# Layer-1 depthwise convolution: from matmuls with tap diagonals to multiplications per channel on three other engines

## The chip, the cores and the metric

The kernel runs on one core of a Trainium2 chip. The metric is the device time of one execution in microseconds, the median over the runs. The profile is that of one execution, taken by the hardware profiler.

## What is computed

Two transformer blocks on 2 × 1024 tokens of 256 channels, with a context of 77 rows. Each block is a cross attention and a mixture of experts. The change lies in the last part, the experts of the second block (layer 1):

```python
x = hidden_states.reshape(T, Hd)
scores = jax.nn.sigmoid(x @ Wr)
_, idx = lax.top_k(scores + router_bias, TOP_K)
...
g = jnp.einsum('th,ehi->tei', x, Wg)
u = jnp.einsum('th,ehi->tei', x, Wu)
hid = jax.nn.silu(g) * u
mlp_out = jnp.einsum('tei,eih->teh', hid, Wd)
routed = jnp.einsum('te,teh->th', cw[:, :E_MLP], mlp_out)
routed = routed + cw[:, E_MLP:E_MLP + 1] * x
routed = routed + cw[:, E_MLP + 2:E_MLP + 3] * x
routed = routed + cw[:, E_MLP + 3:E_MLP + 4] * jax.nn.relu(x)
shared = lax.conv_general_dilated(hidden_states, conv_w, window_strides=(1,), padding=[(KC - 1, 0)], dimension_numbers=('NHC', 'HIO', 'NHC'), feature_group_count=Hd) + conv_b
return routed + SHARED_SCALE * shared
```

There are four expert MLPs of width 128. `shared` is a causal convolution along the tokens with four taps, each channel by itself: output channel c at token t is the sum over j of conv_w[j, c] times x[t + j - 3, c], plus conv_b[c].

## The kernel before

The kernel is one instruction stream for each engine, written out by hand; semaphores (`wait_ge`, `then_inc`) tie them together, and each engine runs its own stream strictly in the order written. Numbers in fp32 are kept as two parts, a rounded one ("h", type fp32r) and the remainder ("l"), so that each product is three matmuls (`RANDL`: hh, hl, lh).

In the last stage the normalised tokens lie transposed in `XT["h"]` and `XT["l"]`: channels on the 128 partitions (two halves, `NC = 2`), tokens along the row, with 4 zero columns ahead. The 2048 tokens are done in four groups of 512 (`GR`, index g), and each group by four experts (`EM`, index e); n = 4 g + e counts the 16 steps. For each n:

- TensorE, `gate_up(n)`: 12 matmuls of 512 columns into a gate and an up bank (two of each, used in turn).
- ScalarE: SiLU of the gate bank (`silu`), then, once VectorE has made `gated`, the rounded copy `gs["h"]`.
- VectorE, `gate(n)`: `gated` = silu × up bank. GpSimd: the remainder `gs["l"]` = gated − rounded (L1029).
- TensorE, `down1(n - 1)`, issued behind `gate_up(n)`: 12 matmuls of 256 columns into two down banks; its two halves wait until VectorE has emptied these banks of step n − 2 (`s_acc1`).
- VectorE, `add1(n - 1)`, issued behind `gate(n)`: four scalar_tensor_tensor of 256 columns (L1910) that weigh the down product with the router's R and add it to X. At the start of each group (e = 0) `own_terms(g)` comes between `gate(n)` and `add1(n - 1)`: one ReLU of 1024 columns (L1878), four multiply-adds of Y into X (L1880), four of reluY into X (L1884). All of these read and write SBUF only.

The convolution is done in steps e = 0 and 1, one channel half c each (i = 2 g + c). `conv(i)` multiplies diagonal matrices `diag` (128 × 128, a tap's weights on the diagonal) with shifted columns of XT: 4 taps × 3 = 12 matmuls of 512 columns into bank 7. ScalarE adds the bias on the way out (`convT`, L1273), TensorE transposes back into bank 6 in step e + 1 (`conv_turn`, L2441), and VectorE adds it to X (`add_conv`, L1894). Ahead of the loop VectorE makes the 16 diagonals (L1855 to L1860) and then the router's choice (L1863 to L1873); GpSimd splits the expert weights. SyncE writes each group's X out when its last `add1` is done.

## Time and profile before

| | us |
|---|---|
| median of 3 runs (lowest, highest) | 1799.57 (1798.77, 1810.02) |
| the profiled execution | 1798.19 |
| its span | 1796.4 |
| mean granted TensorE clock | 0.909 of full speed |
| TensorE busy | 1550.4 (86%) |
| VectorE busy | 1240.3 (69%) |
| GpSimd busy | 897.5 (50%) |
| ScalarE busy | 705.6 (39%) |

The span runs from the first to the last instruction of the trace; the execution's own time is 1.8 us longer. The shares are means over stages that differ. The stage of the change is the last 106 us, from 1690.3.

### The profile page before, as it was taken

Reading aid. Unit: us, or ns where it says so; the run is one execution under the profiler, and the core shown is the slowest. Engines: PE = TensorE matmul, PEld = TensorE weight load, DVE = VectorE, ACT = ScalarE, POOL = GpSimd, SP = SyncE. Lnnn points to the kernel's source line nnn. Section 1 sums busy time; section 2 is a strip of 40 time slices with the busy share of each in tenths; the row PEclk is TensorE's granted clock in tenths of the full one; section 3 lists DMA queues with packets and bytes.
Section 4 is the critical chain, followed back from the end, with each engine's and each line's share of the span. In section 5 each row is a group of like instructions: output and inputs, shape, how many; then the busy total and the mean of one; then the engine's idle time right before and its main releaser. Section 6 shows DMA issues by size and latency. Waiting matters only on the chain.

```text
span 1796.4 us, 44900 instructions
## 1 busy us (share of the span) xinstructions
PE 1550.4 (86%) x18034; PEld 1274.2 (71%) x18034; DVE 1240.3 (69%) x2496; ACT 705.6 (39%) x1312; POOL 897.5 (50%) x861
## 2 busy tenths in 40 slices
PE   1889999999998999999999985399988846798798
PEld 0677788778777778777877764399977824475587
DVE  8757777777777577787777786244488566455765
ACT  1334444444443444444444432155544404232122
POOL 4246566656564356565556561477555606221322
PEclk9999999999999999999999997699999965655699
DMA  9125333433342233344244416587766480700101
GB/s 218 37 59 129 84 84 103 121 92 78 100 122 65 69 83 86 100 124 98 71 108 116 101 40 235 189 265 267 256 239 205 154 137 2 119 2 1 36 12 36
DMA packets 83376, 199.60 MB, mean 111 GB/s; under 512 B 17739, under 2 KB 40835, under 8 KB 82788
## 3 DMA queue, kind: packets, MB, share of 16 engines
q1 hardware_dynamic: 79428, 186.47, 38.8%
q0 software_dynamic: 3744, 10.26, 1.5%
q8 instruction: 146, 2.39, 0.5%
q14 instruction: 58, 0.48, 0.1%
HBM read 104.46 MB, written 39.72 MB: 80 GB/s over the span
## 4 chain that ended last, share of the span: by engine, by line
PE 52%; DVE 21%; POOL 6%; ACT 6%; DMA 5%; issue 5%; DVEq 1%; ACTq 0%; SPq 0%; POOLq 0%
PE ps L1933 20%; PE ps L2032 10%; PE ps L1966 6%; PE ps L2012 6%; PE ps L2013 5%; DVE PR L1426 3%; DMA latf<-wexp 3%; POOL PR L869 3%; ACT hf L1184 2%; DVE hf L1618 2%; ACT hs_h L1186 2%; DVE mxs L1360 2%; POOL wst L881 2%; PE ps L2310 2%; DMA QS<-NM 1%
## 5 line engine op out<-in xcount | busy, mean ns | idle before, releaser
L869 POOL TENSOR_TENSOR PR<-PT 128x512 f16<-128x512 f32 (+1 forms) x416 | 441.3, 1071 | 422.9 <-ACT PT L1092 422.2
L1092 ACT ACTIVATE PT<-ps 128x512 f32<-128x512 f32 (+1 forms) x576 | 323.8, 596 | 366.2 <-PE ps L2013 366.0
L2032 PE MATMUL ps<-V_h,PT 128*128 128x65 f16 (+1 forms) x2304 | 324.6, 197 | 26.7 <-DVE PR L1426 21.0
L2032 PE MATMUL ps<-V_l,PT 128*128 128x65 f16 (+1 forms) x2304 | 320.1, 195 | 0.0
L2032 PE MATMUL ps<-V_l,PR 128*128 128x65 f16 (+1 forms) x2304 | 318.3, 194 | 0.0
L2032 PE MATMUL ps<-V_h,PR 128*128 128x65 f16 (+1 forms) x2304 | 317.9, 194 | 0.0
L2032 PEld LDWEIGHTS ps<-V_h,PT 128*128 128x128 bf16 (+1 forms) x2304 | 226.7, 98 | 121.7 <-issue 48.0
L1360 DVE TENSOR_REDUCE mxs<-ps 128x1 f32<-128x736 f32 x256 | 234.8, 917 | 48.7 <-PE ps L1966 48.7
L2012 PE MATMUL ps<-QA,KA 128*128 128x512 f32 (+1 forms) x576 | 247.8, 430 | 5.6 <-DMA QB<-maxT 4.9
L2013 PE MATMUL ps<-QB,KB 65*128 65x512 f32 (+1 forms) x576 | 231.2, 401 | 0.0
L2032 PEld LDWEIGHTS ps<-V_l,PT 128*128 128x128 bf16 (+1 forms) x2304 | 228.7, 99 | 0.6
L2032 PEld LDWEIGHTS ps<-V_h,PR 128*128 128x128 f16 (+1 forms) x2304 | 227.5, 99 | 0.0
L2032 PEld LDWEIGHTS ps<-V_l,PR 128*128 128x128 f16 (+1 forms) x2304 | 226.1, 98 | 0.0
L1966 PE MATMUL ps<-KA,QA 128*128 128x368 f32 x768 | 197.9, 349 | 29.7 <-issue 17.7
L1358 DVE TENSOR_REDUCE mxs<-ps 128x1 f32<-128x368 f32 x256 | 136.9, 535 | 52.5 <-PE ps L1966 52.5
L1966 PEld LDWEIGHTS ps<-KA,QA 128*128 128x128 f32 x768 | 126.6, 189 | 49.7 <-issue 24.0
L1426 DVE TENSOR_TENSOR PR<-PT 128x512 f16<-128x512 f32 (+1 forms) x160 | 148.9, 946 | 10.6 <-ACT PT L1092 9.5
L936 POOL TENSOR_TENSOR hs_l<-hf,hs_h 128x512 f16<-128x512 f32 x92 | 110.7, 1208 | 61.6 <-ACT hs_h L1186 61.0
L1933 PE MATMUL ps<-xsp_h,wup 128*128 128x128 f16 x1472 | 132.8, 221 | 2.5 <-DVE xsp_l L1607 2.5
L2218 PE MATMUL ps<-wdn,hs_h 128*128 x736 | 123.9, 273 | 9.0 <-POOL hs_l L936 8.9
L1933 PE MATMUL ps<-xsp_l,wup 128*128 128x128 f16 x736 | 127.5, 221 | 0.0
L2012 PEld LDWEIGHTS ps<-QA,KA 128*128 128x128 f32 (+1 forms) x576 | 107.7, 187 | 26.7 <-issue 8.6
(353 smaller groups left out, 3631.0 us busy)
## 6 DMA issues: line engine op xcount, KB each, us to landing
wup<-wsplit SPq DMA_DIRECT2D x46, 1024.0 KB, 5.2
QA<-Q_h SPq DMA_DIRECT2D x64, 256.0 KB, 4.6
latf<-wexp SPq DMA_DIRECT2D x32, 512.0 KB, 4.2
wsplit<-wst SPq DMA_DIRECT2D x32, 512.0 KB, 2.9
KA<-K_h SPq DMA_DIRECT2D x32, 275.5 KB, 3.1
KA<-K_l SPq DMA_DIRECT2D x32, 275.5 KB, 4.0
KB<-K_h SPq DMA_DIRECT2D x32, 275.5 KB, 5.4
QB<-Q_l SPq DMA_DIRECT2D x32, 256.0 KB, 5.6
```

The source lines that it names most:

```text
L869: nc.gpsimd.tensor_tensor(PR[0:m, s % RING, :], PT[0:m, s % RING, :], upper(s)[0:m], ALU.subtract).then_inc(s_rem_pool, 1)
L936: nc.gpsimd.tensor_tensor(hs["l"][:, j % 2, cols], hf[:, n % 3, :], hs["h"][:, j % 2, cols], ALU.subtract).then_inc(s_hlo, 1)
L1092: nc.scalar.activation(PT[0:m, s % RING, :], score_banks[s % 2][0:m], ACT.Exp, scale=HD ** -0.5).then_inc(s_exp, 1)
L1358: nc.vector.tensor_reduce(mxs[:, 0, t:t + 1], ps[:, 2, 0:MAXW], AX.X, ALU.max).then_inc(s_mxfree, 1)
L1360: nc.vector.tensor_reduce(mxs[:, 1, t:t + 1], ps[:, pair:pair + 2, 0:MAXW], AX.XY, ALU.max).then_inc(s_mxfree, 1)
L1426: nc.vector.tensor_tensor(PR[0:m, r % RING, :], PT[0:m, r % RING, :], upper(r)[0:m], ALU.subtract).then_inc(s_rem_dve, 1)
L1933: mm = nc.tensor.matmul(o, l, r, start=(k == 0), stop=(k == n - 1), **kw)
L1966: mm = nc.tensor.matmul(ps[:, 2 + i + (2 if two and a == 1 and t % 2 == 1 else 0), 0:MAXW], q, KA[h][:, MAXC[i]:MAXC[i] + MAXW], start=Tru ...
L2012: nc.tensor.matmul(o, KA[h][:, k], QA[h][:, q], start=True, stop=False)
L2013: nc.tensor.matmul(o, KB[h][0:HD + 1, k], QB[h][0:HD + 1, q], start=False, stop=True) \
L2032: mm = nc.tensor.matmul(pv_bank[:, q, :], p, v, start=(kt == 0 and q == 0 and k == 0), stop=(kt == KT - 1 and k == 3), skip_group_check=True)
L2218: mm = nc.tensor.matmul(out_banks[j % 2], hs[a][:, j % 2, f * P:f * P + P], down_weights(j, f // 4, b, slice(f % 4 * D, f % 4 * D + D)), s ...
```

## The change

The convolution leaves TensorE. There are no diagonals any more. Per group g:

- GpSimd joins the two parts of XT for one channel half into `xf` (`join_tokens`, 515 columns), once for c = 0 ahead of the remainder of step e = 0, once for c = 1 ahead of that of step e = 1.
- ScalarE makes the last tap with the bias for both halves into `convT` (steps e = 0 and 1), and in step e = 0 also the other three taps of half 0 as three products `taps`.
- GpSimd adds these three to `convT[:, 0]` (`taps_even`), behind the remainder of step e = 1.
- VectorE does the other three taps of half 1 by itself (`taps_odd`: three multiply-adds on `convT[:, 1]`), in step e = 2 behind `gate`.
- TensorE's transposes (`conv_turn`) and VectorE's `add_conv` move from the steps e = 1, 2 to e = 2, 3.

```diff
-            dve.wait_ge(s_in3, 16 * 4)
-            link(dve, nc.vector.tensor_copy(cwh[:], cw[:, 0, :]))
...
-                    ins = nc.vector.tensor_scalar(diag[u][:, k, :], ident[:], src, None, ALU.mult)
-            ins.then_inc(s_w3d, 1)
...
+            def join_tokens(g, c):
+                i = NC * g + c
+                if g >= 1:
+                    pool.wait_ge(s_convc, (TAPS + 1) * (g - 1) + (TAPS if c == 0 else TAPS + 1))
+                    if c == 0:
+                        pool.wait_ge(s_cvp, 3 * g)
+                    else:
+                        pool.wait_ge(s_cvv, g)
+                first = PAD - (TAPS - 1) + HALF * (g % 2)
+                cols = slice(first, first + TAPS - 1 + HALF)
+                nc.gpsimd.tensor_tensor(xf[:, i % 2], XT["h"][:, c, g // 2, cols].bitcast(F32),
+                                        XT["l"][:, c, g // 2, cols].bitcast(F32), ALU.add).then_inc(s_conv, 1)
+
+            def taps_even(g):
+                for j in range(TAPS - 1):
+                    pool.wait_ge(s_convc, (TAPS + 1) * g + j + 2)
+                    if j > 0:
+                        pool.wait_ge(s_cvp, 3 * g + j)
+                    nc.gpsimd.tensor_tensor(convT[:, 0], convT[:, 0], taps[:, j], ALU.add).then_inc(s_cvp, 1)
+
+            pool.wait_ge(s_tfree, 3 * XJ)
             for n in range(GR * EM):
+                g, e = divmod(n, EM)
+                if e < NC:
+                    join_tokens(g, e)
                 pool.wait_ge(s_ghi, n + 1)
                 nc.gpsimd.tensor_tensor(gs["l"][:, n % 3], gated[:, n % 2], gs["h"][:, n % 3].bitcast(F32),
                                         ALU.subtract).then_inc(s_glo, 1)
+                if e == 1:
+                    taps_even(g)
...
-                    nc.scalar.activation(convT[:, i % 2], ps[:, 7, :], ACT.Identity, bias=cb[:, e:e + 1]).then_inc(s_convc, 1)
+                    if n == 0:
+                        act.wait_ge(s_in3, 16 * 4)
+                    j = (TAPS - 1) * NC + e
+                    nc.scalar.activation(convT[:, i % 2], xf[:, i % 2, TAPS - 1:], ACT.Identity, bias=cb[:, e:e + 1],
+                                         scale=cw[:, j:j + 1]).then_inc(s_convc, 1)
+                    if e == 0:
+                        if g >= 1:
+                            act.wait_ge(s_cvp, 3 * g)
+                        for j in range(TAPS - 1):
+                            nc.scalar.activation(taps[:, j], xf[:, 0, j:j + HALF], ACT.Identity,
+                                                 scale=cw[:, j * NC:j * NC + 1]).then_inc(s_convc, 1)
...
+            def taps_odd(g):
+                dve.wait_ge(s_convc, (TAPS + 1) * (g + 1))
+                for j in range(TAPS - 1):
+                    k = j * NC + 1
+                    ins = nc.vector.scalar_tensor_tensor(out=convT[:, 1], in0=xf[:, 1, j:j + HALF], scalar=cw[:, k:k + 1],
+                                                         in1=convT[:, 1], op0=ALU.mult, op1=ALU.add)
+                    if j < TAPS - 2:
+                        link(dve, ins)
+                ins.then_inc(s_cvv, 1)
...
-                if 1 <= n % EM <= NC:
-                    add_conv(NC * (n // EM) + n % EM - 1)
+                if n % EM == 2:
+                    taps_odd(n // EM)
+                if n % EM >= 2:
+                    add_conv(NC * (n // EM) + n % EM - 2)
...
+            def conv_turn(i):
                 g, c = divmod(i, NC)
-                if i >= 1:
-                    pe.wait_ge(s_convc, i)
...
-            def conv_turn(i):
-                pe.wait_ge(s_convc, i + 1)
+                if c == 0:
+                    pe.wait_ge(s_cvp, 3 * g + 3)
+                else:
+                    pe.wait_ge(s_cvv, g + 1)
...
-                if n == 0:
-                    pe.wait_ge(s_w3d, 1)
-                if e < NC:
-                    conv(NC * g + e)
-                if 1 <= e <= NC:
-                    conv_turn(NC * g + e - 1)
+                if e >= 2:
+                    conv_turn(NC * g + e - 2)
```

Elsewhere two pairs of semaphores are merged into `s_bounds` and `s_bound`, which counts on where it counted before; no instruction moves by it.

The order of TensorE's instructions at the first transposes of a group. Before, the last matmuls of the convolution (`diag`), then the transposes, then the down product:

```order
L1933 MATMUL ps<-XT_h,diag_h 128x512
L1933 MATMUL ps<-XT_h,diag_l 128x512
L1933 MATMUL ps<-XT_l,diag_h 128x512
L2441 MATMUL ps<-ident,convT 128x128 [waits convolution_bank_free,convolution_copied]
L2441 MATMUL ps<-ident,convT 128x128 x3
L1933 MATMUL ps<-wd_h,g_h 128x256 [waits layer1_down_added,gated_lo_ready]
```

And in the changed kernel, the same place in step e = 2, behind the third expert's gate and up products (`wgu`):

```order
L1971 MATMUL ps<-XT_l,wgu_h 128x512
L1971 MATMUL ps<-XT_h,wgu_l 128x512
L2474 MATMUL ps<-ident,convT 128x128 [waits convolution_bank_free,convolution_taps_by_gpsimd]
L2474 MATMUL ps<-ident,convT 128x128 x3
L1971 MATMUL ps<-wd_h,g_h 128x256 [waits layer1_down_added,gated_lo_ready]
```

The convolution's matmuls are gone, and the transposes wait for GpSimd's additions.

GpSimd before, from the weight splits to the end of the program; the 16 remainders are all that it does in the loop:

```order
L892 TENSOR_TENSOR wgu_h<-wgu_raw,zeros 128x2048 [waits layer1_experts_loaded]
L894 TENSOR_TENSOR wgu_l<-wgu_raw,wgu_h 128x2048 [waits layer1_expert_weights_split]
L892 TENSOR_TENSOR wd_h<-wd_raw,zeros 128x1024
L894 TENSOR_TENSOR wd_l<-wd_raw,wd_h 128x1024 [waits layer1_expert_weights_split]
L1029 TENSOR_TENSOR g_l<-gated,g_h 128x512 [waits gated_hi_ready] x16
```

And in the changed kernel, one group (the second) of the loop:

```order
L1034 TENSOR_TENSOR xf<-XT_h,XT_l 128x515 [waits convolution_taps_by_gpsimd,convolution_last_tap_done]
L1050 TENSOR_TENSOR g_l<-gated,g_h 128x512 [waits gated_hi_ready]
L1034 TENSOR_TENSOR xf<-XT_h,XT_l 128x515 [waits convolution_taps_by_vector,convolution_last_tap_done]
L1050 TENSOR_TENSOR g_l<-gated,g_h 128x512 [waits gated_hi_ready]
L1042 TENSOR_TENSOR convT<-convT,taps 128x512 [waits convolution_last_tap_done]
L1042 TENSOR_TENSOR convT<-convT,taps 128x512 [waits convolution_taps_by_gpsimd,convolution_last_tap_done] x2
L1050 TENSOR_TENSOR g_l<-gated,g_h 128x512 [waits gated_hi_ready] x2
```

Two joins and three additions have come between the four remainders of a group.

## Rows read from the trace of the kernel before

**Rows 1.** The page: span, and busy time of each engine.

```profile
span 1796.4 us, 44900 instructions
...
PE 1550.4 (86%) x18034; PEld 1274.2 (71%) x18034; DVE 1240.3 (69%) x2496; ACT 705.6 (39%) x1312; POOL 897.5 (50%) x861
```

**Rows 2.** Stretches: busy time (and instructions) of each engine, granted clock, DMA.

```profile
core 0: us, PE busy (x) PEld busy (x) DVE busy (x) ACT busy (x) POOL busy (x), PEclk, DMA share, GB/s
1645.00:1654.00 9.00, 9.00 (x33) 7.21 (x33) 0.69 (x1) 0.00 (x0) 0.00 (x0) 0.50 0.00 0
1698.90:1702.40 3.50, 0.00 (x0) 0.00 (x0) 3.26 (x10) 1.25 (x3) 0.55 (x1) 1.00 0.00 0
1702.40:1705.70 3.30, 3.29 (x8) 2.64 (x9) 3.27 (x7) 0.45 (x1) 0.97 (x1) 0.51 0.00 0
...
1717.60:1740.90 23.30, 23.30 (x130) 20.01 (x129) 15.55 (x32) 6.26 (x10) 5.41 (x4) 1.00 0.07 23
1740.90:1764.20 23.30, 23.30 (x130) 20.02 (x129) 15.56 (x32) 6.26 (x10) 5.40 (x4) 1.00 0.07 23
```

**Rows 3.** The chain that ended last, 1679 to 1754: start, us, what.

```profile
1679.94 1.32 DVE cwh L1855
...
1692.66 0.15 DVE logits L1863
...
1700.43 0.70 DVE gated L1902
...
1707.02 0.44 PE ps L2441 x4
...
1730.34 0.44 PE ps L2441 x4
...
1753.68 0.44 PE ps L2441 x4
```

**Rows 4.** TensorE in order of time: first matmul of each product, 1717 to 1725.

```profile
1717.60 0.39 PE L1933 MATMUL ps<-XT_h,wgu_h 128*128 128x512 f32 x1
...
1720.39 0.40 PE L1933 MATMUL ps<-XT_h,diag_h 128*128 128x512 f32 x1
...
1723.18 0.28 PE L1933 MATMUL ps<-wd_h,g_h 128*128 128x256 f32 x1
...
1724.61 0.39 PE L1933 MATMUL ps<-XT_h,wgu_h 128*128 128x512 f32 x1
```

**Rows 5.** ScalarE in order of time: router exponentials, then a SiLU and a rounding.

```profile
1690.05 0.28 ACT L1256 ACTIVATE logits<-ps 128x128 f32<-128x128 f32 x1 [1.24 <-PE ps L2148]
...
1720.59 0.60 ACT L1262 ACTIVATE silu<-ps 128x512 f32<-128x512 f32 x1 [2.19 <-PE ps L1933]
1722.00 0.62 ACT L1266 CAST g_h<-gated 128x512 fp32r<-128x512 f32 x1 [0.81 <-DVE gated L1902]
```

**Rows 6.** VectorE in order of time from the second group's start.

```profile
1721.88 0.69 DVE L1878 TENSOR_SCALAR reluY<-Y 128x1024 f32<-128x1024 f32 x1
1722.60 2.71 DVE L1880 SCALAR_TENSOR_TENSOR X<-Y,rw,X 128x256 f32<-128x256 f32 x4
1725.35 1.67 DVE L1884 SCALAR_TENSOR_TENSOR X<-reluY,R,X 128x256 f32<-128x256 f32 x4
1727.06 1.66 DVE L1910 SCALAR_TENSOR_TENSOR X<-ps,R,X 128x256 f32<-128x256 f32 x4
1728.75 0.69 DVE L1902 TENSOR_TENSOR gated<-silu,ps 128x512 f32<-128x512 f32 x1
```

**Rows 7.** GpSimd in order of time: the remainder of the same group's first step.

```profile
1722.70 1.54 POOL L1029 TENSOR_TENSOR g_l<-gated,g_h 128x512 fp32r<-128x512 f32 x1 [2.92 <-ACT g_h L1266]
```

**Rows 8.** Lines L1880 and L1029: duration in ns, min/median/max.

```profile
L1880 DVE SCALAR_TENSOR_TENSOR X<-Y,rw,X x16: 471/478/1517, 1701.8 to 1771.5; 128x256 f32<-128x256 f32 x16
...
L1029 POOL TENSOR_TENSOR g_l<-gated,g_h x16: 1262/1293/1545, 1701.9 to 1788.5; 128x512 fp32r<-128x512 f32 x16
```

**Rows 9.** TensorE at the end: the last gate/up pair ends where this starts.

```profile
1786.19 0.28 PE L1933 MATMUL ps<-wd_h,g_h 128*128 128x256 f32 x1
```

More of the change, by code:

```diff
@@ L265, in program @@
         wds = {k: sb3("wd_" + k, [P, EM, D], F32R) for k in "hl"}
-        cw = sb3("cw", [P, 2, TAPS * NC])
-        cwh = sb3("cwh", [P, TAPS * NC], F32R)
-        diag = {k: sb3("diag_" + k, [P, TAPS * NC, P], F32R) for k in "hl"}
+        cw = sb3("cw", [P, TAPS * NC])
+        xf = sb3("xf", [P, 2, TAPS - 1 + HALF])
+        taps = sb3("taps", [P, TAPS - 1, HALF])
         cb = sb3("cb", [P, NC])
@@ L387, in program @@
         s_w3 = sem("layer1_expert_weights_split")
-        s_conv = sem("convolution_bank_full")
-        s_convc = sem("convolution_copied")
+        s_conv = sem("convolution_tokens_joined")
+        s_convc = sem("convolution_last_tap_done")
+        s_cvp, s_cvv = sem("convolution_taps_by_gpsimd"), sem("convolution_taps_by_vector")
         s_convt = sem("convolution_transposed")
@@ L805, in _ @@
             sp.wait_ge(s_a1e, OUT_JOB + 4 * GR)
-            for dst, src in ((wgu_raw[:], wgu), (wd_raw[:], wd), (cw[:, 0, :], convw), (cb[:], convb)):
+            for dst, src in ((wgu_raw[:], wgu), (wd_raw[:], wd), (cw[:], convw), (cb[:], convb)):
                 sp.dma_start(dst, src).then_inc(s_in3, 16)
@@ L913, in _ @@
             rstds(pool, TB, TB)
-            pool.wait_ge(s_wb, 1)
-            nc.gpsimd.partition_all_reduce(wscale[:, 4:8], wscale[:, 0:4], P, RMAX).then_inc(s_wbr, 1)
+            pool.wait_ge(s_bounds, 2)
+            nc.gpsimd.partition_all_reduce(wscale[:, 4:8], wscale[:, 0:4], P, RMAX).then_inc(s_bound, 1)
             def scatter_tokens(t, k):
@@ L1003, in add_group @@
                 nc.gpsimd.tensor_tensor(xs, xs, ys, ALU.add).then_inc(s_res, 1)
-            pool.wait_ge(s_vb, 1)
-            nc.gpsimd.partition_all_reduce(vb[:, 1:2], vb[:, 0:1], P, RMAX).then_inc(s_vbr, 1)
+            pool.wait_ge(s_bounds, 3)
+            nc.gpsimd.partition_all_reduce(vb[:, 1:2], vb[:, 0:1], P, RMAX).then_inc(s_bound, 1)
             for k in range(K1S):
@@ L1532, in _ @@
             nc.vector.tensor_reduce(wscale[:, 2:3], flat(b1r), AX.X, ALU.max, apply_absolute_value=True)
-            nc.vector.memset(wscale[:, 3:4], 0.0).then_inc(s_wb, 1)
-            dve.wait_ge(s_wbr, 1)
+            nc.vector.memset(wscale[:, 3:4], 0.0).then_inc(s_bounds, 1)
+            dve.wait_ge(s_bound, 2)
             link(dve, nc.vector.scalar_tensor_tensor(out=wscale[:, 8:9], in0=wscale[:, 4:5], scalar=2.0 * D, in1=wscale[:, 6:7],
@@ L1778, in _ @@
                     nc.vector.tensor_reduce(vb[0:S, 0:1], V1f[0:S].rearrange("p b h d -> p (b h d)"), AX.X, ALU.max,
[L1779 removed]
+                                            apply_absolute_value=True).then_inc(s_bounds, 1)
                 if i == VS_AFTER:
[L1781 removed]
+                    dve.wait_ge(s_bound, 3)
                     link(dve, nc.vector.tensor_scalar(vs1[:, 2:3], vb[:, 1:2], 1e-30, None, ALU.max))
@@ L1854, in _ @@
             dve.wait_ge(s_in3, 16 * 4)
-            link(dve, nc.vector.tensor_copy(cwh[:], cw[:, 0, :]))
-            link(dve, nc.vector.tensor_tensor(cw[:, 1, :], cw[:, 0, :], cwh[:].bitcast(F32), ALU.subtract))
-            for k in range(TAPS * NC):
-                for i, u in enumerate("hl"):
-                    src = cwh[:, k:k + 1].bitcast(F32) if u == "h" else cw[:, 1, k:k + 1]
-                    ins = nc.vector.tensor_scalar(diag[u][:, k, :], ident[:], src, None, ALU.mult)
-            ins.then_inc(s_w3d, 1)
             dve.wait_ge(s_rexp, 2)
@@ L2423, in down1 @@
                 return mm
-            def conv(i):
+            def conv_turn(i):
                 g, c = divmod(i, NC)
-                if i >= 1:
-                    pe.wait_ge(s_convc, i)
-                first = PAD - (TAPS - 1) + HALF * (g % 2)
-                product(ps[:, 7, :], [(diag[v][:, j * NC + c, :], XT[u][:, c, g // 2, first + j:first + j + HALF])
-                                      for j in range(TAPS) for u, v in RANDL]).then_inc(s_conv, 1)
-            def conv_turn(i):
-                pe.wait_ge(s_convc, i + 1)
+                if c == 0:
+                    pe.wait_ge(s_cvp, 3 * g + 3)
+                else:
+                    pe.wait_ge(s_cvv, g + 1)
                 if i == 0:
```

6 lines of the change are left out of this document (removed).

## The prediction

> **What bounds the kernel now.** I read the page's first part for the span: 1796.4 us, TensorE busy 86% of it [rows 1]. The change touches only the last stage, the layer-1 experts, so the question is what ends last there. The views by stretch answer it: from 1717.60 to 1764.20 TensorE is busy 23.30 of every 23.30 us, VectorE 15.6, ScalarE 6.3, GpSimd 5.4, and the granted clock is 1.00 [rows 2]. In the chain that ended last the transposes of the convolution (L2441) come back every 23.3 us (1707.02, 1730.34, 1753.68), with only TensorE between them [rows 3]. So one group of 512 tokens costs 23.3 us, and TensorE is the bound of the stage.
>
> TensorE's timeline gives the pieces [rows 4]: a gate/up pair of 12 matmuls takes 2.79 us (1717.60 to 1720.39), a convolution of 12 as much (to 1723.18), a down product 1.43 (to 1724.61), a transpose turn 0.44 [rows 3]. Check: 4 × 2.79 + 4 × 1.43 + 2 × 2.79 + 2 × 0.44 = 23.3.
>
> **Removed.** 96 convolution matmuls, 2 × 2.79 = 5.6 us of TensorE per group. What is left for TensorE is 17.8 us per group. Also removed are the tap diagonals on VectorE, 1679.94 to 1692.66 in the chain [rows 3]. They do not free 12.7 us: the router logic behind them waits for ScalarE's exponentials, which end at 1690.33 [rows 5]. So the first gate multiplication comes at 1700.43 − 2.3 = 1698.1.
>
> **Added, and where it queues.** ScalarE gets 3 more multiplications and a base term from SBUF in place of one from PSUM, about 0.7 each as its 512-column rows of 0.60 and 0.62 suggest [rows 5]. They sit in front of the second SiLU of a group, which VectorE doesn't want for another 5 us, so they cost nothing; without that cover they would cost 2.1 us a group. VectorE gets 3 multiply-adds of 512 columns. The trace has none of that size with both tensors in SBUF; between the 256-column one (0.48) [rows 8] and twice that, I take 0.75. They add 2.3 us to 15.6, so VectorE's work alone becomes 17.9 us, as much as TensorE's. GpSimd gets 2 joins and 3 additions, each like the remainder at L1029 (1.26 at least, 1.29 median, 1.55 at most) [rows 8]: 6.5 us on top of 5.4. By sums nobody needs 23.3 us any more. By order they do.
>
> **The new chain.** TensorE's queue now waits, behind the gate/up pair of each group's third expert and ahead of the transposes, for GpSimd's third addition; the down product and everything after it queue behind that wait. GpSimd's additions stand behind the remainder of the second expert; this waits for ScalarE's rounding, that for the second gate multiplication, and that stands on VectorE behind own_terms and the down additions of the last expert of the group before. Before, all this was hidden, since TensorE had a convolution to do at that point. I follow one group from the end of its first gate/up pair (1720.39 before):
> - SiLU and first gate multiplication: 1720.39 to 1721.88 [rows 4, 6], 1.49.
> - own_terms: 1721.88 to 1727.06 [rows 6], 5.18. I add 1.3 for a second port wait (below): 6.48.
> - four down additions 1.69 (1727.06 to 1728.75), second gate multiplication 0.69 [rows 6].
> - rounding on ScalarE 0.62 and 0.03 of hand-over [rows 5]: 0.65. Remainder on GpSimd 1.29 and 0.08: 1.37 [rows 8].
> - three additions on GpSimd, each waiting for the one before: 3 × 1.32 = 3.95, and 0.75 for one port wait: 4.7.
> - transposes 0.44, down 1.43, gate/up 2.79, transposes 0.44, down 1.43, next group's gate/up 2.79: 9.32.
>
> Sum 1.49 + 6.48 + 1.69 + 0.69 + 0.65 + 1.37 + 4.7 + 9.32 = 26.4 us against 23.3: **3.1 us more per group**, twice (groups 2 and 3 of four).
>
> Last group: down to its last gate/up pair the chain is 26.4 − 0.44 − 1.43 − 2.79 = 21.7. Before, that pair ended at 1786.19 [rows 9], 19.2 after 1720.39 + 2 × 23.3 = 1767.0. The tail behind it (10.2 us to the span's end) stays. So 2.5 more. First group: from the gate multiplication at 1698.1 the same chain, with 0.6 in place of 1.49, less the down additions, which now stand behind the second gate multiplication: 26.4 − 1.49 + 0.6 − 1.69 = 23.8, so 1721.9. Before, after 3.5 us without matmuls, the clock was at its lower level (0.51 granted, 1.2 GHz) from 1702.40 to 1705.70 for 8 matmuls [rows 2], 0.41 us each instead of 0.233: 1.5 us. Here TensorE idles some 5 us at the same place, and again before the transposes, so I charge 1.5: 1723.4 against 1720.4, 3.0 more, the 2.3 already in it.
>
> Total 3.0 + 3.1 + 3.1 + 2.5 = **11.7 us**. The profiled execution took 1798.19, so 1809.9 by its measure; the median of the runs shown is 1.4 above it, so 1811.
>
> **The port waits.** The four multiply-adds of L1880 read two tensors in SBUF and run against GpSimd's remainder. Twelve of sixteen take 0.48, one in each group up to 1.52, while that remainder runs (1722.70 for 1.54) [rows 7, 8]; the same kind of instruction at L1884, with GpSimd idle, needs 1.67 for four [rows 6]. So one such meeting costs VectorE 1.04 us. The change puts a join right behind that remainder, inside own_terms: a second meeting, 1.3. The three new multiply-adds (two tensors in SBUF each) meet the three GpSimd additions: at least one of these waits a full 0.75. That is 2.05 of the 3.1; without it the sum is +3.7 in all, 1803; if every addition and every join takes the 1.55 maximum and one more addition waits, a group costs 2 us more: 1819.
> The Trainium skill has a rule here (SBUF — State Buffer, section "Who interferes with whom"): a VectorE instruction with two SBUF inputs and a GpSimd instruction that reads SBUF exclude each other for a whole instruction, and whoever comes first holds the port. By that rule the sum goes to the 1811 side, without it to the 1803 side. The 1.52 us row agrees with it.
>
> **Rivals.**
> *The clock stays low (slower).* TensorE idles about 4.5 us before the first down product of each group and about 4 before the transposes. In the trace, 3.5 us without matmuls ended at half clock [rows 2]. If the low level lasts over the last part of the chain, its two gate/up pairs take 12 × 0.41 = 4.9 each and the two down products 12 × 0.273 = 3.3 each (33 such matmuls in 9.00 us at 0.50) [rows 2], against 2.79 and 1.43: 8 us per group, 24 in three groups and 4 in the last, less the 1.5 charged: 1837. Against it: the low level after 1702.40 lasted only 3.3 us of dense matmuls, and if the clock falls at the first gap, the work up to the second (4.2 us, 8.2 at low clock) fits nearly whole into the 7.4 us from the start of the second gate multiplication to the transposes. It makes the change slower by over 1% (18 us) as soon as it costs over 6.3 us in all, 1.6 per group, which is one such low stretch on the path in each group.
> The Trainium skill warns of this (TensorE: Matmul & The Clock Gate, "Why this matters for your kernels"): idle gaps between bursts put the clock back to its low level. By that rule this rival comes true in part; the row after 1702.40 agrees.
> *No port waits.* The chain as it stands with the costs of before: 1803. Against it: the L1880 row.
> *TensorE stays the bound (faster).* If the GpSimd additions were done before TensorE gets to the transposes, a group would cost 18 us: 3 × 5.3 saved, 2.3 at the start and 2.8 for the convolution on the path there: 1779. Against it: by the order in each queue the additions cannot begin before the second remainder.
> *The change does nothing:* excluded, the built kernel's order lacks the 96 matmuls.
>
> **How the numbers follow.** Forecast with port waits 0.60, around 1811 (1803 to 1820); clock low 0.18 (1820 to 1838); no port waits 0.19 (1799 to 1804); TensorE bound 0.03. The range 1801 to 1829 leaves out the last, the upper half of the clock rival and the lowest of the no-wait case, under 2 in 10. A measurement of this kernel tells about 1%, 18 us. Slower by more: the clock rival and the top of the forecast, 0.26. Faster by more: 0.03. Within: 0.71.
>
> **What would show it.** In the profile after: the transposes of a group's first convolution half come every 26 us instead of 23.3; TensorE waits twice per group, once on VectorE's down additions and once on GpSimd (about 4 us each); own_terms takes 6.5 instead of 5.2, with two long instructions among its first four; granted clock mostly 1.00 but with falls. I am wrong if TensorE has no wait on GpSimd at the transposes, if own_terms is unchanged, or if the clock is low for most of the stage.

## The result, and the profile after

The changed kernel takes 1811.5 us (median), the kernel before 1800.0 in the runs beside it: ratio 1.0056, 95% interval 1.0044 to 1.0068. One of its 20 executions took 2881.4 us, for a reason that no run shows, and is left out of the ratio; the others took 1807.8 to 1816.3. The prediction was 1811. The profiled execution took 1810.84.

First the page of the changed kernel: span, and busy time of each engine. In all such lines PE is TensorE (PEld its weight loads), DVE VectorE, ACT ScalarE and POOL GpSimd; L and a number is a line of the kernel.

```profile
span 1809.1 us, 44750 instructions
...
PE 1545.4 (85%) x17938; PEld 1268.3 (70%) x17938; DVE 1243.9 (69%) x2490; ACT 713.0 (39%) x1324; POOL 925.9 (51%) x881
```

The shares hardly differ from [rows 1]; the 96 matmuls are gone from the count, and yet TensorE is only 5 us less busy. In the stage itself it is 12.0 us less (95.7 before, 83.7 now), where 96 matmuls of 0.233 us make 22.4: some of the rest ran at the lower clock. Ahead of the stage, where nothing of TensorE's was changed, it is 6.9 us busier in this execution. The whole span says little about the stage, then: of the 12.7 us between the two spans 2.6 lie ahead of it. So I measure the **stage** from the end of the router's exponentials on ScalarE (1692.69 + 0.28 here, 1690.33 before) to the span's end: 116.1 us against 106.1. I cut it at the start of each group's ReLU on VectorE (L1904; 1701.62, 1727.30, 1752.83 and 1779.39): "first" is from the exponentials to the second group's ReLU, then two middle groups, then the last.

| | first | 2nd | 3rd | last | stage |
|---|---|---|---|---|---|
| before | 31.6 | 23.3 | 23.3 | 27.9 | 106.1 |
| after | 34.3 | 25.5 | 26.6 | 29.7 | 116.1 |
| forecast difference | 3.0 | 3.1 | 3.1 | 2.5 | 11.7 |
| measured difference | 2.8 | 2.2 | 3.2 | 1.8 | 10.1 |

Stretches of the changed kernel: the two middle groups, then parts of them. The columns are busy time and instructions of each engine (TensorE, its weight loads, VectorE, ScalarE, GpSimd), the granted clock, and the DMA engines' share and GB/s.

```profile
1727.30:1752.83 25.53, 19.64 (x106) 16.67 (x106) 19.89 (x36) 8.03 (x13) 11.88 (x9) 0.93 0.06 21
1752.83:1779.39 26.56, 21.35 (x106) 17.59 (x106) 19.98 (x35) 8.03 (x13) 11.90 (x9) 0.87 0.06 20
1731.00:1734.50 3.50, 0.00 (x0) 0.00 (x1) 3.43 (x9) 0.08 (x1) 0.09 (x1) 1.00 0.00 0
1735.00:1738.50 3.50, 3.50 (x16) 3.11 (x15) 2.52 (x6) 1.33 (x2) 1.88 (x2) 0.53 0.44 150
1759.50:1765.00 5.50, 4.95 (x18) 4.50 (x19) 3.63 (x9) 1.33 (x2) 2.72 (x3) 0.50 0.28 95
```

In [rows 2] TensorE was busy for all of the 23.30 us. Now nobody is busy for all of the 25.53: TensorE 19.6, VectorE 19.9, GpSimd 11.9. The group lasts longer than any engine's work, which is what a chain through several engines looks like. The third row is TensorE idle, the fourth the low clock behind it. TensorE's two waits of the group, in order of time (in brackets: idle before, and what ended it):

```profile
1734.53 0.36 PE L1971 MATMUL ps<-wd_h,g_h 128*128 128x256 f32 x1 [4.36 <-DVE X L1946]
1742.03 0.66 PE L2474 MATMUL ps<-ident,convT 128*128 128x128 f32 x4 [1.53 <-POOL convT L1042]
```

And the chain that ended last, through the second group (start, us, what):

```profile
1726.70 0.69 DVE gated L1938
1727.39 0.61 DVE reluY L1904
...
1728.03 3.75 DVE X L1906 x4
...
1732.20 1.28 DVE X L1910 x3
...
1735.20 0.70 DVE gated L1938
...
1735.92 0.63 ACT g_h L1289
...
1736.62 1.29 POOL g_l L1050
1737.90 1.24 POOL convT L1042
...
1739.28 1.29 POOL convT L1042
...
1740.71 1.28 POOL convT L1042
...
1742.03 0.66 PE ps L2474 x4
1742.68 4.18 PE ps L1971 x24
```

Read it beside the prediction's list: own_terms to the first down addition 6.2 (forecast 6.48), down additions 1.69, second gate multiplication, rounding and remainder 2.70 together (2.71), three additions 4.13 (4.7), then 10.8 to the next group's ReLU (9.32 + 1.49). In [rows 3] the transposes had only TensorE ahead of them; here GpSimd stands there, with VectorE in front of it.

The lines that are new or changed: duration in ns, min/median/max.

```profile
L1906 DVE SCALAR_TENSOR_TENSOR X<-Y,rw,X x16: 471/990/1526, 1702.3 to 1783.4; 128x256 f32<-128x256 f32 x16
...
L1910 DVE SCALAR_TENSOR_TENSOR X<-reluY,R,X x16: 476/479/485, 1706.1 to 1785.1; 128x256 f32<-128x256 f32 x16
...
L1928 DVE SCALAR_TENSOR_TENSOR convT<-xf,cw,convT x12: 744/858/1877, 1711.3 to 1796.6; 128x512 f32<-128x512 f32 x12
...
L1042 POOL TENSOR_TENSOR convT<-convT,taps x12: 1264/1280/1527, 1710.5 to 1792.8; 128x512 f32<-128x512 f32 x12
...
L1034 POOL TENSOR_TENSOR xf<-XT_h,XT_l x8: 1283/1384/1477, 1693.3 to 1781.7; 128x515 f32<-128x515 f32 x8
```

L1906 is the L1880 of [rows 8]: its minimum is the same 471, its median went from 478 to 990, while L1910 (the L1884 of [rows 6]), with no GpSimd work beside it, stayed at 480.

### The profile page after: what moved, and what is told of

It is laid out like the page before. It is cut to its first block, busy times and chain, and to the rows that moved or that the text cites. A ratio compares the mean times of both kernels' runs of the same rounds, so it can differ in the third digit from the quotient of the medians.

```text
span 1809.1 us, 44750 instructions
## 1 busy us (share of the span) xinstructions
PE 1545.4 (85%) x17938; PEld 1268.3 (70%) x17938; DVE 1243.9 (69%) x2490; ACT 713.0 (39%) x1324; POOL 925.9 (51%) x881
## 4 chain that ended last, share of the span: by engine, by line
PE 48%; DVE 21%; POOL 8%; ACT 6%; issue 6%; DMA 5%; DVEq 1%; ACTq 0%; SPq 0%; POOLq 0%
PE ps L1971 17%; PE ps L2070 9%; PE ps L2004 5%; PE ps L2050 5%; PE ps L2051 5%; DMA latf<-wexp 4%; POOL PR L866 3%; DVE PR L1459 3%; ACT hf L1207 2%; POOL wst L878 2%; DVE hf L1651 2%; ACT hs_h L1209 2%; DVE mxs L1393 2%; PE ps L2348 2%; DVE wtmp L1487 1%
## 5 line engine op out<-in xcount | busy, mean ns | idle before, releaser
L2070 PE MATMUL ps<-V_h,PT 128*128 128x65 f16 (+1 forms) x2304 | 325.0, 197 | 25.8 <-DVE PR L1459 20.1
L2070 PEld LDWEIGHTS ps<-V_h,PT 128*128 128x128 bf16 (+1 forms) x2304 | 226.9, 98 | 120.6 <-issue 47.9
```

The source lines that it names most:

```text
L2070: mm = nc.tensor.matmul(pv_bank[:, q, :], p, v, start=(kt == 0 and q == 0 and k == 0), stop=(kt == KT - 1 and k == 3), skip_group_check=True)
```

## The experiments

Each run was timed in turns with the kernel before, as the result was. The ratio is that of all these executions to those of the kernel before and its interval; it is not exactly the quotient of the two medians (1.0063 for the result, where the ratio is 1.0056). The stages are read from the profile, which is of one execution for each run. All of them in one table (us):

| run | median | ratio, 95% interval | first | 2nd | 3rd | last | stage |
|---|---|---|---|---|---|---|---|
| 1 additions early | 1817.0 | 1.0082, 1.0060 to 1.0103 | 31.8 | 28.8 | 28.1 | 33.5 | 122.2 |
| 2 joins early | 1805.9 | 1.0033, 1.0013 to 1.0053 | 33.5 | 26.3 | 24.6 | 29.7 | 114.1 |
| 3 dead matmuls, e = 0 and 1 | 1815.0 | 1.0065, 1.0040 to 1.0090 | 35.0 | 27.1 | 27.1 | 31.3 | 120.6 |
| 4 half 1's sum in PSUM | 1810.0 | 1.0039, 1.0023 to 1.0055 | 34.7 | 25.5 | 25.6 | 29.7 | 115.5 |
| 5 own_terms split | 1804.5 | 1.0013, 0.9997 to 1.0029 | 34.1 | 24.3 | 26.2 | 28.5 | 113.0 |
| 6 no additions | 1807.0 | 1.0027, 1.0010 to 1.0045 | 30.1 | 26.4 | 25.2 | 30.5 | 112.2 |
| 7 half 0 on TensorE | 1797.1 | 0.9975, 0.9961 to 0.9989 | 31.7 | 22.2 | 22.2 | 26.3 | 102.4 |
| 8 runs 2, 4 and 5 together | 1805.4 | 1.0030, 1.0012 to 1.0047 | 30.8 | 25.9 | 24.9 | 30.2 | 111.8 |
| 9 as 7, reluY terms later | 1795.2 | 0.9974, 0.9958 to 0.9990 | 30.1 | 22.0 | 22.0 | 27.7 | 101.7 |
| 10 both waits filled | 1808.8 | 1.0056, 1.0033 to 1.0079 | 35.4 | 25.8 | 26.0 | 30.0 | 117.2 |
| 11 as 8, both waits filled | 1801.7 | 1.0004, 0.9986 to 1.0023 | 33.0 | 23.3 | 24.9 | 27.5 | 108.6 |
| 12 before, own_terms split | 1801.9 | 1.0006, 0.9990 to 1.0023 | 33.5 | 23.3 | 23.3 | 28.6 | 108.7 |

The first part varies by itself: run 12 has the same instructions as the kernel before up to the first group's ReLU, and this came 11.9 us behind the exponentials instead of 10.7. So the middle groups carry the readings, and differences of the stage under some 2 us decide nothing. Nor is the profiled execution the median one: that of run 2 took 1813.9 us, 8.0 above its median, run 5's was 3.9 above, those of runs 9 and 11 4.1 and 3.7 below. Much of that lies ahead of the stage: the exponentials end anywhere from 1687.1 (run 10) to 1698.1 (run 2).

### Does GpSimd's work hold VectorE up? (runs 1, 2 and 4)

Run 1 puts the three additions ahead of the second remainder:

```diff
+                if e == 1:
+                    taps_even(g)
                 pool.wait_ge(s_ghi, n + 1)
                 nc.gpsimd.tensor_tensor(gs["l"][:, n % 3], gated[:, n % 2], gs["h"][:, n % 3].bitcast(F32),
                                         ALU.subtract).then_inc(s_glo, 1)
-                if e == 1:
-                    taps_even(g)
```

> Only GpSimd's order changes: the three additions of half 0 come ahead of the remainder of step e = 1 instead of behind it, so TensorE's transposes no longer wait for them. Measure: the last stage, from the end of the router exponentials on ScalarE to the span's end: 106.1 us before, 116.1 in the changed kernel. Port theory (mine): the additions now fall into own_terms, whose second four multiply-adds (L1910) also read two tensors in SBUF; three of these wait a whole addition each, own_terms grows from 6.1 to 8 or 9 us, against 1.5 us of wait saved at the transposes: a group takes 26 to 27.5 us instead of 25.5, the stage 118 to 122. Rival, only the order in the queues matters and the ports don't: own_terms stays at 6.1, the wait at the transposes goes, a group takes 24 us, the stage 110 to 112.

No wait of TensorE on the additions was left, and the stage became 6 us longer. The periods of 28.8 and 28.1 are longer even than the 26 to 27.5 expected. The two lines of own_terms in run 1:

```profile
L1906 DVE SCALAR_TENSOR_TENSOR X<-Y,rw,X x16: 484/1495/1523, 1704.9 to 1788.3; 128x256 f32<-128x256 f32 x16
...
L1910 DVE SCALAR_TENSOR_TENSOR X<-reluY,R,X x16: 471/920/1498, 1709.7 to 1792.9; 128x256 f32<-128x256 f32 x16
```

With GpSimd at work all the way, four L1906 take 4.75 us instead of 2.71, four L1910 3.56 instead of 1.67: 3.9 us more than in [rows 6], 2.9 more than in the changed kernel. And nothing was won behind it. From the second group's first down product to the next ReLU it is 18.7 us (18.3 in the changed kernel), although no addition lies there now: TensorE waited 7.2 us ahead of that down product, the granted clock was 0.51 from 1735.0 to 1741.5, and VectorE's multiply-adds stand ahead of its next down additions. Run 6 below shows the same two things by themselves. The rival, own_terms unchanged and the order in the queues alone decides, is refuted.

Run 2 takes the joins out of own_terms:

```diff
-                if e < NC:
-                    join_tokens(g, e)
...
+                if e == EM - 1 and g + 1 < GR:
+                    for c in range(NC):
+                        join_tokens(g + 1, c)
```

> Both joins of a group move from the steps e = 0 and 1 to the end of the group before (the first group's ahead of the loop), where VectorE runs nothing with two SBUF inputs. The work is the same. Port theory: own_terms loses the second meeting and goes from 6.1 back to 5.1 us, which is on the chain in each group: the stage falls by 3 to 4 us from 116.1, to 112 or 113. Rival, the join is not what stretches own_terms: own_terms stays at 6.1 and the stage at 116.

own_terms went back to 5.2 us, as in [rows 6]; the four multiply-adds took 2.7 again. That saves 1.0 us of chain, and the third group's period of 24.6 shows it. The second group took 26.3. There the clock fell behind the transposes (run 2, stretch):

```profile
1746.30:1750.00 3.70, 3.70 (x17) 3.31 (x16) 3.67 (x6) 0.00 (x0) 0.90 (x1) 0.54 0.00 0
```

The expected stage of 112 to 113 was missed by 1 us for that reason: I had not counted on the clock changing its place.

Run 4 leaves half 1's running sum in PSUM, so that its multiply-adds read one tensor from SBUF instead of two:

```diff
-                    nc.scalar.activation(convT[:, i % 2], xf[:, i % 2, TAPS - 1:], ACT.Identity, bias=cb[:, e:e + 1],
+                    nc.scalar.activation(ps[:, 7, :] if e else convT[:, 0], xf[:, i % 2, TAPS - 1:], ACT.Identity, bias=cb[:, e:e + 1],
...
-                    ins = nc.vector.scalar_tensor_tensor(out=convT[:, 1], in0=xf[:, 1, j:j + HALF], scalar=cw[:, k:k + 1],
-                                                         in1=convT[:, 1], op0=ALU.mult, op1=ALU.add)
+                    ins = nc.vector.scalar_tensor_tensor(out=convT[:, 1] if j == TAPS - 2 else ps[:, 7, :], in0=xf[:, 1, j:j + HALF],
+                                                         scalar=cw[:, k:k + 1], in1=ps[:, 7, :], op0=ALU.mult, op1=ALU.add)
```

> The running sum of half 1 is kept in PSUM bank 7 (free now) until the last tap, so that VectorE's three multiply-adds have one SBUF input each. Port theory: they no longer wait for GpSimd's additions: three take 2.3 us instead of 3.4 (4.3 in the first group). They are off the chain while the clock is high, and on it in the group after a long low clock, so the stage gains 0 to 1.5 us: 114.5 to 116. Rival, a multiply-add of this size simply takes 1.15 us: no change of the 3.4 us.

```profile
L1928 DVE SCALAR_TENSOR_TENSOR ps<-xf,cw,ps x8: 747/753/757, 1713.0 to 1794.9; 128x512 f32<-128x512 f32 x8
L1928 DVE SCALAR_TENSOR_TENSOR convT<-xf,cw,ps x4: 747/748/748, 1714.5 to 1795.7; 128x512 f32<-128x512 f32 x4
```

No multiply-add waits any more (maximum 757 ns against 1877), and none of GpSimd's additions (at most 1290). The stage is 0.6 us shorter, as expected for something that lay mostly beside TensorE's work. The third group took 25.6 instead of 26.6 with the clock as low as before (0.53 from 1760.0 to 1766.8): its down product no longer waits for VectorE. (The last tap writes to SBUF, as the second row's names show, and still reads `ps`.)

The three runs agree with the rule that the prediction weighed (the Trainium skill, SBUF — State Buffer, "Who interferes with whom"): a VectorE instruction with two SBUF inputs waits for GpSimd, the one with an input in PSUM does not.

### Is it the chain or TensorE's sum? (runs 3, 5 and 12)

Run 3 puts the 24 matmuls a group back at their old places, with results that nobody uses:

```diff
+                if e < NC:
+                    first = PAD - (TAPS - 1) + HALF * (g % 2)
+                    product(ps[:, 7, :], [(wgus[v][:, j, 0, e, :], XT[u][:, e, g // 2, first + j:first + j + HALF])
+                                          for j in range(TAPS) for u, v in RANDL])
```

> The 96 matmuls of the old convolution come back on TensorE at their old places, as dead work: same count and shape, into bank 7, which nobody reads; the convolution itself is still done by the three other engines. Chain theory: TensorE idles 4.4 us ahead of the first down product and 1.5 ahead of the transposes of each group, so 5.6 us of matmuls per group cost nothing: the stage stays within 115 to 117.5, and the clock no longer falls in that gap. If the falls of the clock cost something, the stage gets shorter, down to 114. Rival, TensorE's own work still sets the time: 2 x 2.79 us more per group, the stage 125 to 138.

5.6 us of work a group cost 1.6 and 0.5 us. By the TensorE theory they should have cost 5.6. But by the chain theory they should have cost nearly nothing: the stage of 120.6 lies above the expected 115 to 117.5, though below the rival's 125. The chain that ended last in run 3, at the transposes:

```profile
1743.64 1.11 PE ps L2474 x4
1744.76 5.24 PE ps L1971 x24
```

The same work takes 0.66 + 4.18 in the changed kernel. That is 1.5 us, and it is the clock: with the first wait filled its fall lay no longer there, where the time was spare, but behind the second wait, where it was not.

Run 5 takes 1.67 us of VectorE's work off the chain without changing any sum:

```diff
                 if n % EM == 0:
                     own_terms(n // EM)
+                if n % EM == 1:
+                    relu_terms(n // EM)
```

(`relu_terms` is the second loop of own_terms.)

> The changed kernel, in which the second half of own_terms (the four multiply-adds on reluY, 1.67 us a group) is moved from behind a group's first gate multiplication to behind its second one. Chain theory: the first place is on the path from the first gate multiplication to GpSimd's additions, the second is not (VectorE has nothing due for the next 4 us while GpSimd adds), so each of the four groups loses 1.7 us: stage (from the end of the router's exponentials to the span's end) 109 to 111 us instead of 116.1, median 1804 to 1807. If the moved instructions meet GpSimd's additions at the port, one or two of them take 1.3 instead of 0.42 and the additions end up to 1 us later: 112 to 114. Rival (sums of work set the time, TensorE or VectorE): no instruction is added or removed, stage stays within 1 us of 116.

The middle groups fell by 1.2 and 0.4 us, the last by 1.2, and the median to 1804.5: a gain, as only the chain theory has it, of half the size. The expectation allowed for moved instructions that meet GpSimd's additions; they met its remainder, which stands on the chain just ahead of these. In the second group the four took 2.70 us instead of 1.67, the remainder 1.60 instead of 1.29 and the additions 4.31 instead of 4.13, so 0.5 of the 1.7 us came back. In the third group the clock fell on the chain once more. Run 5, chain, the 24 matmuls behind the transposes of the second and the third group:

```profile
1741.85 4.18 PE ps L1976 x24
...
1766.41 5.78 PE ps L1976 x24
```

Run 12 does the same to the kernel before, with `relu_terms` at the fourth step:

> The kernel before, with the reluY half of own_terms moved behind a group's fourth gate multiplication and nothing else. There TensorE is busy without a break in the middle groups, so VectorE's order has cover: periods stay at 23.3 us; only the first group, where TensorE waits for VectorE at the start, may gain up to 1.7 us. Stage 104.4 to 106.2 instead of 106.1, ratio 1.000 within 0.2%. Rival (own_terms sets the time in both kernels): 5 us or more gained.

Middle groups of 23.32 and 23.32: where TensorE is the bound, own_terms has cover, and moving half of it buys nothing. The stage was longer than expected, 2.0 us in the first part (1.2 of them ahead of anything that the edit moves), and 0.7 in the last group, where the moved instructions stand ahead of the last additions.

### What does the clock cost? (runs 10, 11 and 6)

Run 10 fills both waits with 12 dead matmuls each:

```diff
+                if e in (1, 2):
+                    first = PAD - (TAPS - 1) + HALF * (g % 2)
+                    product(ps[:, 7, :], [(wgus[v][:, j, 0, e - 1, :], XT[u][:, e - 1, g // 2, first + j:first + j + HALF])
+                                          for j in range(TAPS) for u, v in RANDL])
                 if e >= 2:
                     conv_turn(NC * g + e - 2)
```

> The changed kernel with 12 dead matmuls (2.8 us, results unused) in each of TensorE's two waits of a group: behind the second gate/up pair and behind the third. It leaves the chain over the other engines as it is and takes away only what lets the clock fall. Chain theory with a small clock term: the low stretches (0.50 to 0.53 granted for 3 to 5 us in each group) go, of which only the third group's lay on the chain (1.1 us) and part of the first group's; periods of 25.2 to 25.7 us, stage 113 to 115.5 instead of 116.1. Clock theory (the low level is most of what was lost): stage 110 or less. TensorE-bound theory (work put back on TensorE costs its time): 20 us more, stage above 125.

```profile
1722.40:1748.24 25.84, 23.70 (x130) 19.87 (x130) 20.57 (x35) 8.03 (x13) 12.60 (x9) 1.00 0.06 21
1748.24:1774.19 25.95, 23.82 (x130) 19.89 (x130) 20.61 (x36) 8.04 (x13) 12.63 (x9) 1.00 0.06 21
```

The granted clock is 1.00 in both middle groups, TensorE is 4 us busier in the first of them than in the changed kernel, and the periods are 25.8 and 26.0 against 25.5 and 26.6. TensorE still waits in each, 1.6 us for the down additions and 0.6 for GpSimd, so it is not the bound. This is the cleanest view of the chain: 25.9 us with no clock loss, and the ratio to the kernel before is the same 1.0056. (The additions took 4.42 here instead of 4.13. With the third gate multiplication earlier, a multiply-add met the third of them, 1.55 us.) The 2 us and more per group that the change loses are the chain's, not the clock's. The first group still fell to 0.56 from 1711 to 1714. The expected stage of 113 to 115.5 was missed, mostly in the first and the last group; the middle ones came 0.1 to 0.3 us above the expected 25.2 to 25.7.

Run 8 combines the edits of runs 2, 4 and 5:

> The changed kernel with three edits together: both joins in the last step of the group before, half 1's running sum in PSUM, the reluY half of own_terms behind the second gate multiplication. Whole convolution off TensorE. Chain theory: the gains add, 2.0 and 0.6 us as measured for the first two, 5 to 6.7 for the third: stage 107 to 109 us, median 1801 to 1805, so no better than the kernel before (106.1), because GpSimd's three additions (4.1 us) stay ahead of the transposes. Rival: without port waits TensorE's 17.8 us a group show through, stage under 100.

It gave 111.8 instead of 107 to 109. The chain's terms had shrunk, but the clock now fell onto it in both middle groups. A stretch of run 8, and the transposes and 24 matmuls of both groups in its chain:

```profile
1732.50:1738.00 5.50, 5.50 (x22) 5.02 (x22) 2.86 (x6) 0.00 (x0) 0.95 (x1) 0.51 0.01 3
...
1732.27 1.12 PE ps L2482 x4
1733.39 6.31 PE ps L1979 x24
...
1758.17 0.93 PE ps L2482 x4
1759.11 5.50 PE ps L1979 x24
```

Against 0.66 + 4.18 in the changed kernel that is 2.6 and 1.6 us more. Without them both periods would be 23.3.

Run 11 adds 6 dead matmuls in each of the two waits (`for j in range(2)`, into bank 6):

> The changed kernel with joins early, half 1's sum in PSUM and the reluY half of own_terms moved (stage 111.8 us, periods 25.9 and 24.9), and now 6 dead matmuls (1.4 us, results unused) in each of TensorE's two waits of a group. There the chain over the other engines adds up to some 22.7 us a group, yet 25 were measured, with 0.50 to 0.53 granted for 5 to 6 us behind the second wait. If the clock on the chain is what ate the gain: no low stretch is left, periods of 22.7 to 23.7 us, stage 102 to 106, median 1797 to 1801, level with the kernel before. Rival (another wait ate it): periods stay at 25, stage 111 to 113.

The first middle group took 23.3 us, as expected (22.7 to 23.7), the second 24.9; by that and a first part of 33.0 the stage of 108.6 missed its 102 to 106. The chain of run 11 tells them apart, transposes and the 24 matmuls behind them:

```profile
1733.03 0.66 PE ps L2482 x4
1733.69 4.18 PE ps L1979 x24
...
1756.35 1.12 PE ps L2482 x4
1757.46 5.26 PE ps L1979 x24
```

All other pieces of the two groups agree within 0.05 us. So this fall of the clock on the chain costs 1.54 us, and that is the whole difference of the periods (1.60). With it gone, the convolution off TensorE costs as much per group as on it (23.3).

Run 6 leaves out GpSimd's three additions:

```diff
-                if e == 1:
-                    taps_even(g)
...
-                    pe.wait_ge(s_cvp, 3 * g + 3)
+                    pe.wait_ge(s_convc, (TAPS + 1) * g + TAPS)
```

> The changed kernel without GpSimd's three additions a group: ScalarE still makes the products, but half 0 of the convolution is left with its base term alone (three taps of half 0 are missing from the output). It prices the wait at the transposes. Chain theory: TensorE no longer waits for GpSimd there; what comes last then is the down product that waits for VectorE's down additions behind own_terms: 1.49 + 6.18 + 1.69 + 0.7 + 12.1 of TensorE = 22.2 us a group instead of 25.5 to 26.6: stage 101 to 106 us instead of 116.1, median 1796 to 1801. Rival (the additions lie beside another wait that ends as late, such as the clock or VectorE's sum): less than 4 us gained, stage above 112.

The first group became 4.2 us shorter. The middle ones did not: 26.4 and 25.2, where 22.2 was expected. The stage of 112.2 is what the rival had said: less than 4 us gained, since another wait ends as late. The chain of run 6 behind the first wait of the second group:

```profile
1730.40 3.83 PE ps L1965 x15
1734.22 3.88 issue
1738.11 0.69 DVE gated L1932
1738.80 0.67 DVE convT L1922
1739.49 1.89 DVE convT L1922
...
1743.81 2.87 PE ps L1965 x18
```

```profile
1730.40:1735.90 5.50, 5.50 (x19) 4.92 (x20) 3.07 (x7) 1.34 (x2) 1.28 (x1) 0.50 0.28 95
```

Two things took the place of the additions. The low clock behind the first wait, which was spare time as long as GpSimd was still adding, is now on the chain: 12 down matmuls and 7 gate/up matmuls, 5.7 us (1730.40 to 1736.06) instead of 1.43 + 7 × 0.233 = 3.1, so 2.6 us. And VectorE's three multiply-adds stand ahead of its down additions, so TensorE's next down product comes 5.7 us behind the gate multiplication; TensorE's own sum from the end of the gate/up pair (1737.2) would have reached it at 1742.3, 1.5 us earlier. 2.6 + 1.5 = 4.1 of the 4.2 us that were missed.

### A version that is faster than both (runs 7 and 9)

Half 0 goes back to TensorE (48 matmuls, eight diagonals), half 1 stays on ScalarE and VectorE; GpSimd has one join a group and no addition. The order of the steps in run 7, TensorE's, VectorE's and GpSimd's loop in turn (`conv(g)` is the old `conv` for half 0):

```diff
+                if e == 1:
+                    conv(g)
...
-                if n % EM == 2:
-                    taps_odd(n // EM)
+                if n % EM == 1:
+                    relu_terms(n // EM)
+                    taps_odd(n // EM)
...
-                if e == 1:
-                    taps_even(g)
+                if e == EM - 1 and g + 1 < GR:
+                    join_tokens(g + 1)
```

> Half 0 of the convolution is back on TensorE (48 matmuls, between a group's second gate/up pair and the down product), half 1 is by a ScalarE base term and three VectorE multiply-adds behind the second gate multiplication; GpSimd has one join a group, done in the group before, and no additions; the reluY half of own_terms stands behind the second gate multiplication. TensorE's work is 20.5 us a group, VectorE's 17.9. Chain theory: with no GpSimd addition ahead of the transposes, TensorE's sum is what is left, 20.5 to 21.5 us a group against 23.3 in the kernel before: stage 96 to 100 us (before: 106.1), median 1790 to 1794, faster than before by 0.3 to 0.6%. Rival (any work moved from TensorE to the other engines comes back as a wait, through the port or the clock): 23 us a group or more, median 1799 or above.

```profile
1724.39:1746.57 22.18, 20.77 (x118) 17.86 (x118) 18.68 (x35) 6.18 (x10) 6.98 (x5) 1.00 0.07 24
...
1736.15 0.36 PE L1971 MATMUL ps<-wd_h,g_h 128*128 128x256 f32 x1 [1.41 <-DVE X L1945]
```

0.25% faster than the kernel before, with an interval that leaves out 1, though below the 1% that the prediction took as its bound. The middle groups gained 1.1 us each at full clock; I had expected 1.8 to 2.8, and a stage of 96 to 100 where 102.4 came. TensorE still waits 1.4 us a group for down additions that queue on VectorE.

Run 9 moves `relu_terms` on to the fourth step:

```diff
                 if n % EM == 1:
-                    relu_terms(n // EM)
                     taps_odd(n // EM)
+                if n % EM == 3:
+                    relu_terms(n // EM)
```

> As the last hybrid (half 0 of the convolution on TensorE, half 1 on ScalarE and VectorE, no GpSimd additions), but the reluY half of own_terms moved on from behind a group's second gate multiplication to behind its fourth, where VectorE is idle for over 3 us. In the hybrid TensorE waits 1.85 us a group (1734.30 to 1736.15) for down additions that queue on VectorE behind these four multiply-adds (2.71 us). Chain theory: that wait goes and TensorE's sum is left, 20.5 us a group instead of 22.2, four times: stage (end of the router's exponentials to span end) 95 to 97 us instead of 102.4, median 1789 to 1792, 0.4 to 0.6% faster than the kernel before. Rival (the moved instructions come back as a wait behind the fourth gate multiplication): 22 us a group, stage above 101.

```profile
1717.67:1739.62 21.95, 20.77 (x118) 17.72 (x117) 19.80 (x35) 6.18 (x10) 7.15 (x5) 1.00 0.07 25
...
1738.35 0.36 PE L1972 MATMUL ps<-wd_h,g_h 128*128 128x256 f32 x1 [1.18 <-DVE X L1945]
```

The rival came true here: 22.0 us a group instead of 20.5, a stage of 101.7 instead of 95 to 97. The wait at the one place became one of 1.18 us behind the fourth gate multiplication. The moved instructions met the remainder there (2.70 for four instead of 1.67), and VectorE, busy 19.8 of 21.95 us, has no idle place left in which a block of them costs nothing. The median is 2 us lower than run 7's, the ratio the same.

## Why the prediction was right, step by step

- *Bound before: TensorE alone.* Right. In run 12, 1.67 us of VectorE's work moved and the period stayed 23.3.
- *The new chain through own_terms, rounding, remainder and additions.* Right, piece by piece in the chain above, and shown from three sides: less work on the chain is a gain (run 5), more work on TensorE hardly a loss (runs 3 and 10), and with the clock at 1.00 throughout the period is 25.9 (run 10).
- *Second port wait in own_terms, 1.3 us.* Mechanism right, the size 1.03: four L1906 took 3.74 instead of 2.71. Run 2 removes it, run 1 adds 1.0 more.
- *Three additions with one port wait, 4.7 us.* Mis-sized: 4.1. I had the three multiply-adds meet the additions. In the second group the third gate multiplication came only at 1741.22, since its gate/up pair ran at low clock, and the multiply-adds behind it met the remainder instead, beside TensorE's work. In the first group the additions took 4.6, with two of them at 1.5, and in run 10, at full clock, 4.42: the size of this term hung on the clock.
- *Four multiplications on ScalarE cost nothing.* Right: no wait for ScalarE in the chain except its rounding.
- *First group 3.0, with 1.5 for a low clock.* 2.8, though this part varies by over 1 us by itself. The low clock was at the transposes and behind them, 1.12 + 5.12 us where the second group takes 0.66 + 4.18: 1.4.
- *Middle groups 3.1 each.* 2.2 and 3.2. The 0.9 less is the additions and own_terms above. The third group has 1.0 us of low clock on top (0.50 from 1759.5 to 1765): the third gate multiplication and the multiply-adds came so late that a down product waited for VectorE. The forecast had the clock at no cost there, so this group came out by two errors of opposite sign.
- *Last group 2.5.* 1.8, again the shorter chain.
- *TensorE waits twice a group, about 4 us each.* The first wait was 4.36. The second was 1.53 in the second group and 0.42 in the third: the low clock behind the first wait had used up the rest.
- *The total, 11.7 us and a median of 1811.* The stage gave 10.1, and 0.56% of 1800 is 10.1 as well (interval 7.9 to 12.2). That the median came within 0.5 us of the forecast is luck; the mechanism is not.
- *The rival that the clock stays low, 8 us a group (1837).* Wrong in size. The clock did fall in every group, but the low level lasted 3 to 7 us at a time, and a fall on the chain cost 1.5 us (runs 3 and 11), at most 2.6 (run 8). Part of the 8 us was a misread row: the 33 matmuls in 9.00 us of [rows 2] don't stand back to back, and twelve down matmuls at the low level took 2.70 us in run 6 (1730.40 to 1733.10), not 3.3. The remark that a fall behind the first wait fits into the spare time ahead of the second was right, and run 6 shows it from the other side. The Trainium skill's warning (TensorE: Matmul & The Clock Gate, "Why this matters for your kernels"), that idle gaps put the clock back, agrees with the traces; what it costs depended on where the fall lay. A gap did not always do it, as the two waits of run 11 at the end of this text show.
- *No port waits* is refuted by runs 1, 2 and 4; *TensorE stays the bound* by runs 3 and 10. That the additions could be had out of the way for 15.9 us of gain was doubly wrong: done early they hold up own_terms by 2.9 us and win nothing behind it (run 1), and left out they uncover the clock and VectorE's queue (run 6).

Left open: why the first part varies by over 1 us between kernels that are alike there, what decides whether the clock falls behind a wait, and how often and where it falls in executions that were not profiled.

## What to carry to other kernels

Work taken off the bound engine is a gain only if it doesn't come back as a step in a chain between engines: here 5.6 us a group were removed and 2 to 3 were lost, with no engine busy for more than some 80% of the group. Moving half of it, with none of GpSimd's additions ahead of the transposes, gave what the whole did not, if only 0.25%. When TensorE gets gaps, ask of each gap whether the work right behind it is on the chain: in runs 2, 3, 6 and 8, where one wait was filled, shortened or gone, a fall of the clock lay on the chain and ate the gain.

## What the runs showed of the hardware

- Two waits of the same length before the same instruction, in one execution, ended differently (run 11, TensorE in order of time). The second group's matmuls went on at 1.00, the third's at 0.62 from 1756.0 to 1760.5:

```profile
1733.03 0.66 PE L2482 MATMUL ps<-ident,convT 128*128 128x128 f32 x4 [2.15 <-POOL convT L1042]
...
1756.35 1.12 PE L2482 MATMUL ps<-ident,convT 128*128 128x128 f32 x4 [2.15 <-POOL convT L1042]
```

- A multiply-add on VectorE with both tensors in SBUF, 744 ns alone, took up to 1877 ns beside one GpSimd instruction of 1.3 us (changed kernel, L1928); with one tensor in PSUM it took 747 to 757 in all twelve cases (run 4).
- A 512-column multiplication on ScalarE by a factor per channel, SBUF to SBUF, took 0.81 us with a bias tensor (L1299, eight cases of 809 to 817 ns) and 0.71 without (L1305, twelve of 706 to 711).
